# Layer norm of a feed-forward's first batch and its weight split, done inside the projection ahead of it

**Profiler page.** The page is one execution under the profiler, slowest core; times in us unless marked ns, Lnnn a source line. Parts: engine busy times, 40 slices in busy tenths (PEclk is TensorE's granted clock), DMA queues, the critical chain, the costliest instruction groups (busy, mean ns, idle before and its releaser), DMA issues. The chain is left out here.

```text
span 1232.8 us, 22275 instructions
## 1 busy us (share of the span) xinstructions
PE 1142.6 (93%) x7502; PEld 909.3 (74%) x7502; DVE 925.4 (75%) x2124; ACT 764.5 (62%) x1405; POOL 635.7 (52%) x1078
## 2 busy tenths in 40 slices
PE   6899999987697799999999999999999999999768
PEld 4443444334574689999999999999999999999646
DVE  5677877773725788888888888888888888888452
ACT  3256566665243677676776777777677676767323
POOL 4010400000440687777777687687777778667520
PEclk9799999999798999999999999999999999999889
DMA  5333333320302011110210201211111210111020
GB/s 166 52 47 47 50 47 53 45 31 1 119 1 73 17 45 45 65 46 31 80 45 32 80 31 46 78 33 46 65 46 42 68 46 31 46 37 40 16 68 1
DMA packets 23448, 60.50 MB, mean 49 GB/s; under 512 B 3367, under 2 KB 8359, under 8 KB 22183
## 3 DMA queue, kind: packets, MB, share of 16 engines
q1 hardware_dynamic: 23335, 59.07, 18.4%
HBM read 44.67 MB, written 2.33 MB: 38 GB/s over the span
## 5 line engine op out<-in xcount | busy, mean ns | idle before, releaser
L1651 DVE SCALAR_TENSOR_TENSOR l_conv<-l_proj_q,par,l_conv 128x511 f32<-128x511 f32 (+2 forms) x192 | 142.4, 742 | 114.3 <-ACT l_conv L1567 112.0
L676 DVE TENSOR_REDUCE a_neg_max<-a_scores 128x1 f32<-128x512 f32 x240 | 154.2, 684 | 59.6 <-PE a_scores L414 59.5
L595 ACT ACTIVATE a_probs<-a_scores_t 128x1024 f32<-128x1024 f32 x128 | 130.1, 1025 | 84.4 <-PE a_scores_t L432 84.2
L1573 ACT ACTIVATE l_conv<-l_conv,par 128x512 f32<-128x512 f32 x128 | 92.5, 723 | 90.2 <-DVE l_conv L1651 90.2
L1393 POOL TENSOR_TENSOR l_k_tok<-l_normed,k_norm 128x384 f32<-128x384 f32 x64 | 64.9, 1014 | 158.3 <-ACT l_normed L1584 158.3
L1651 DVE SCALAR_TENSOR_TENSOR l_conv<-l_proj_k,par,l_conv 128x511 f32<-128x511 f32 (+2 forms) x192 | 142.8, 744 | 4.6
L1584 ACT ACTIVATE l_normed<-l_turn_q,l_shift,l_scale 128x128 f32<-128x128 f32 x256 | 96.5, 458 | 26.1 <-POOL l_shift L1385 26.0
L1383 POOL TENSOR_TENSOR l_scale<-l_small,l_minus_half 128x8 f32<-128x8 f32 x64 | 105.2, 1644 | 5.0
L1584 ACT ACTIVATE l_normed<-l_turn_k,l_shift,l_scale 128x128 f32<-128x128 f32 x256 | 97.4, 482 | 0.0
L414 PE MATMUL a_scores<-a_stack 48*128 48x512 f32 x240 | 76.8, 441 | 15.7 <-DVE a_neg_max L676 12.6
L1527 PE MATMUL l_outp<-l_masked,l_values 128*128 128x128 f32 x512 | 89.5, 277 | 0.9 <-DVE x_tok L1679 0.9
(11 more groups left out here) (317 smaller groups left out, 3495.4 us busy)
## 6 DMA issues: line engine op xcount, KB each, us to landing
l_keep<-keep_rows SPq DMA_DIRECT2D x64, 448.0 KB, 3.5
a_stack<-a_dense SPq DMA_DIRECT2D x90, 128.0 KB, 5.1
head_raw<-w_heads SPq DMA_DIRECT2D x8, 1024.0 KB, 6.7
x_tok<-x SPq DMA_DIRECT2D x4, 512.0 KB, 7.8
wo_raw<-w_o SPq DMA_DIRECT2D x1, 2048.0 KB, 10.6
out<-x_tok SPq DMA_DIRECT2D x1, 1920.0 KB
a_stack<-a_max_rows_t SPq DMA_DIRECT2D x64, 4.0 KB
ctx_tok<-w_qkv SPq DMA_DIRECT2D x1, 768.0 KB, 6.2
```

What stands on the lines that cost most here:

```text
L595: act.activation(probs[:, n % 2, 2 * half:2 * half + 2, :], scores_t[half][:], ACT.Exp, scale=SOFT_SCALE).then_inc(probs_done, 1)
L676: dve.tensor_reduce(neg_max[:, g % 2, at:at + 1], max_bank(g, j), AX.X, ALU.max, negate=True).then_inc(max_done, 1)
L1573: act.activation(conv[:, w, m, :], conv[:, w, m, :], ACT.Silu, bias=par[:, h, 2 * TAPS + w:2 * TAPS + w + 1]).then_inc(act_sem[w], 1)
L1651: ins = dve.scalar_tensor_tensor(conv[:, w, m, s:], proj[w][:, 0:SEQ - s], par[:, h, tap:tap + 1], conv[:, w, m, s:], ALU.mult, ALU.add)
```

**Starting point.**

| | us |
|---|---|
| median of three executions | 1235.08 |
| profiled execution | 1234.63 |
| its span, from first to last instruction | 1232.8 |
| TensorE matmul busy in the span | 1142.6 |
| VectorE busy | 925.4 |
| ScalarE busy | 764.5 |
| GpSimd busy | 635.7 |
| `project_context`, first transpose to last addition | 299.28 to 316.65 |
| TensorE idle from its last matmul there to the first of the feed-forward | 7.1 |
| normalisation of one batch on VectorE (4 tiles) | 1.34 |
| low part of `w_in` on VectorE | 0.71 |

**Computes.**

```python
x = x + softmax_attention(layernorm(x)) @ Wproj.T + bproj   # x: 4 x 512 x 256, float32
x = x + ffn(layernorm(x))        # the stage that the change touches
x = x + gated_linear_attention(layernorm(x))
x = x + ffn(layernorm(x))

def layernorm(x): return (x - mean(x)) / sqrt(var(x) + 1e-5)

def ffn(x):                      # W1, W3, W2: 256 x 256, Wr: 8 x 256
    route_probs = softmax(x @ Wr.T)
    routes_k, indices_k = top_k(route_probs, 2)
    gates = routes_k / sum(routes_k)
    h = silu(silu(x @ W1.T) @ W3.T) @ W2.T
    out = zeros_like(x)          # rows 0 to 7 alone receive something
    for k in range(2):
        out = out.at[indices_k[:, k]].add(gates[:, k:k+1] * h)
    return out
```

**Patch.** The raw `w_in` is loaded with the attention's other weights, ahead of the attention. `project_context` splits it, takes the statistics of batches 0 and 1, and normalises, transposes and splits batch 0, with the transposes between the last two halves of the projection. The feed-forward starts at the router of batch 0. The layer norms share one set of tiles: in the attention the buffer of normalised tiles has two turns instead of one, and the linear attention's `conv` lies in the same memory. The last feed-forward keeps its order.

```diff
@@ def layer_norm
-def layer_norm(nc, ctx, semaphore, tag, x_tok, ident, xn_hi, xn_lo, xt, tiles, group, depth=2):
+def layer_norm(nc, ctx, semaphore, tag, x_tok, ident, xn_hi, xn_lo, xt, tiles, group, depth=2, shared=None):
...
+    stats, mean_var, var_eps, rstd, minus_half, xn = shared or (
+        sb("stats", [P, tiles, 6]), sb("mean_var", [P, tiles, 2]), sb("var_eps", [P, tiles]), sb("rstd", [P, tiles]),
+        sb("minus_half", [P, group]), sb("xn", [P, depth, group, D]))
@@ def softmax_attention
-        ln = layer_norm(nc, ctx, semaphore, "a", x_tok, ident, xn_hi, xn_lo, xt, NT, TPB, 1)
+        ln = layer_norm(nc, ctx, semaphore, "a", x_tok, ident, xn_hi, xn_lo, xt, NT, TPB, 2, norm_tiles)
@@ def project_context, TensorE
                 for half in range(2):
                     n = 2 * b + half
+                    if n == 2 * NB - 1:
+                        pe.wait_ge(lo_done, KD * (NB - 1))
+                        ln.transpose(pe, 0, turned[0])
@@ def project_context, ScalarE
                 for k in range(KD):
                     act.activation(ctx_hi[:, b % 2, k, :], turned[b % 2][k][:], ACT.Copy).then_inc(hi_done, 1)
+                if b == 0:
+                    act.activation(w_in_hi[:], w_in_raw[:], ACT.Copy).then_inc(w_in_hi_done, 1)
+            ln.high_parts(act, 0, turned[0])
+
+        @block.gpsimd
+        def _(pool):
+            ln.constants(pool)
+            for g in range(2):
+                ln.deviations(pool, g)
@@ def project_context, VectorE
                     dve.tensor_tensor(x_tok[:, t:t + 2, :], acc[n % 4][:], x_tok[:, t:t + 2, :],
                                       ALU.add).then_inc(added, 1)
+                if b == 0:
+                    dve.wait_ge(added, 2)
+                    ln.statistics(dve, 0)
+                elif b == 1:
+                    dve.wait_ge(w_in_hi_done, 1)
+                    dve.tensor_tensor(w_in_lo[:], w_in_raw[:], f32(w_in_hi[:]), ALU.subtract).then_inc(w_in_lo_done, 1)
+                    ln.normalise(dve, 0)
+                elif b == 2:
+                    dve.wait_ge(added, 4)
+                    ln.statistics(dve, 1)
+            ln.low_parts(dve, 0, turned[0])
@@ def norm_and_ffn
+        counted, done = (2, 1) if ln else (0, 0)
...
             if ahead:
-                sp.dma_start(w_in_raw[:], w_in).then_inc(w_loaded, 16)
                 ahead.load(sp)
...
-            ln.constants(pool)
-            for g in range(NB):
+            if counted == 0:
+                ln.constants(pool)
+            for g in range(counted, NB):
                 ln.deviations(pool, g)
...
-            ln.transpose(pe, 0)
-            if ahead:
-                pe.wait_ge(w_lo_ready, 1)
+            if done == 0:
+                ln.transpose(pe, 0, xt)
             router(0)
-            ln.transpose(pe, 1)
+            ln.transpose(pe, 1, xt)
...
-            if ahead:
-                act.wait_ge(w_loaded, 16)
-                act.activation(w_in_hi[:], w_in_raw[:], ACT.Copy).then_inc(w_hi_ready, 1)
-            ln.high_parts(act, 0)
+            if done == 0:
+                ln.high_parts(act, 0, xt)
...
-            for g in range(NB):
+            for g in range(counted, 2):
+                ln.statistics(dve, g)
+            for g in range(done, NB):
                 ln.normalise(dve, g)
-                if g >= 1:
-                    ln.low_parts(dve, g - 1)
-                if g + 2 < NB:
-                    ln.statistics(dve, g + 2)
-            ln.low_parts(dve, NB - 1)
+                if g >= done + 1:
+                    ln.low_parts(dve, g - 1, xt)
+                if g - done + 2 < NB:
+                    ln.statistics(dve, g - done + 2)
+            ln.low_parts(dve, NB - 1, xt)
@@ def linear_attention
-        conv = sb("conv", [P, 2, 2, SEQ])
+        conv = norm_tiles[-1][:].rearrange("p a t d -> p (a t d)").rearrange("p (a b s) -> p a b s", a=2, b=2)
@@ def build
-            loads = ((proj_w[:], w_proj), (bias_rows[:], b_proj.to_broadcast([P, D])), (ffn[3][:], w_out),
+            w_in_raw = sb("w_in_raw", [P, KD, D + NE], scope=first)
+            loads = ((w_in_raw[:], w_in), (proj_w[:], w_proj), (bias_rows[:], b_proj.to_broadcast([P, D])), (ffn[3][:], w_out),
```

More of the change, by code:

```diff
@@ L58 @@
     pass
-def layer_norm(nc, ctx, semaphore, tag, x_tok, ident, xn_hi, xn_lo, xt, tiles, group, depth=2):
-    cols, turns = group * P, len(xt)
+def layer_norm(nc, ctx, semaphore, tag, x_tok, ident, xn_hi, xn_lo, xt, tiles, group, depth=2, shared=None):
+    cols, turns = group * P, len(xt) if xt else 1
     def sb(name, shape):
         return ctx.enter_context(nc.sbuf_tensor(f"ln_{name}_{tag}", shape, F32))
[L69 to L74, removed]
+    stats, mean_var, var_eps, rstd, minus_half, xn = shared or (
+        sb("stats", [P, tiles, 6]), sb("mean_var", [P, tiles, 2]), sb("var_eps", [P, tiles]), sb("rstd", [P, tiles]),
+        sb("minus_half", [P, group]), sb("xn", [P, depth, group, D]))
     stats_done, aggregated, half_set, eps_added, rstd_ready, normed, transposed, hi_done, lo_done = (
@@ L124, in low, with transpose @@
         dve.tensor_tensor(xn_lo[:, k, c], bank, f32(xn_hi[:, k, c]), ALU.subtract).then_inc(lo_done, 1)
-    def transpose(pe, g):
+    def transpose(pe, g, banks=None):
+        banks = banks or xt[g % turns]
         if g >= turns:
@@ L131, in transpose, with high_parts, low_parts @@
             for k in range(KD):
-                last = pe.transpose(xt[g % turns][k][:, t * P:(t + 1) * P], xn[:, g % depth, t, k * P:(k + 1) * P], ident[:])
+                last = pe.transpose(banks[k][:, t * P:(t + 1) * P], xn[:, g % depth, t, k * P:(k + 1) * P], ident[:])
                 if t == group - 1:
                     last.then_inc(transposed, 1)
-    def high_parts(act, g):
+    def high_parts(act, g, banks=None):
         for k in range(KD):
-            high(act, g, k, xt[g % turns][k][:])
-    def low_parts(dve, g):
+            high(act, g, k, (banks or xt[g % turns])[k][:])
+    def low_parts(dve, g, banks=None):
         for k in range(KD):
-            low(dve, g, k, xt[g % turns][k][:])
+            low(dve, g, k, (banks or xt[g % turns])[k][:])
     steps = Steps()
@@ L149, in layer_norm, with softmax_attention @@
     return steps
-def softmax_attention(nc, semaphore, x, w_qkv, w_stack, loads, bias_rows, x_tok, xn_hi, xn_lo, ident, ctx_tok):
+def softmax_attention(nc, semaphore, x, w_qkv, w_stack, loads, bias_rows, x_tok, xn_hi, xn_lo, ident, ctx_tok, norm_tiles):
     groups = NB * KD
@@ L752, in _, with project_context @@
             normalise(groups * quads - 1)
-def project_context(nc, semaphore, w, ctx_tok, ident, x_tok):
+def project_context(nc, semaphore, w, ctx_tok, ident, x_tok, ln, w_in):
     with ExitStack() as ctx:
@@ L762, in project_context @@
         acc = [ctx.enter_context(nc.psum_tensor(f"p_acc{i}", [P, 2, D], F32)) for i in range(4)]
+        w_in_raw, w_in_hi, w_in_lo = w_in
+        w_in_hi_done, w_in_lo_done = (semaphore(s) for s in ("p_w_in_hi_done", "p_w_in_lo_done"))
         w_hi_ready, w_lo_ready, turned_done, hi_done, lo_done, acc_done, added = (
@@ L828, in _, with norm_and_ffn @@
                                       ALU.add).then_inc(added, 1)
-def norm_and_ffn(nc, semaphore, tag, weights, xn_hi, xn_lo, ident, x_tok, w_in=None, ahead=None, out=None):
+                if b == 0:
[9 more added lines that the diff above has]
+            ln.low_parts(dve, 0, turned[0])
+def norm_and_ffn(nc, semaphore, tag, weights, xn_hi, xn_lo, ident, x_tok, norm_tiles, ln=None, ahead=None, out=None):
     w_in_hi, w_in_lo, w3, w2 = weights
@@ L846, in sem @@
             return semaphore(f"f_{name}_{tag}")
-        w_in_raw = sb("w_in_raw", [P, KD, D + NE])
         hidden_t = sb("hidden_t", [P, KD, NB * SEQ])
@@ L868, in norm_and_ffn @@
         summed_t = sb("summed_t", [P, KD, NE])
-        xt = [[psum(f"xt{k}", [P, SEQ]) for k in range(KD)]]
+        xt = [psum(f"xt{k}", [P, SEQ]) for k in range(KD)]
         up = [psum(f"up{i}", [P, SEQ]) for i in range(2)]
@@ L876, in norm_and_ffn @@
         tail = turned[:, NT * NE:].rearrange("p (k e) -> p k e", e=NE)
-        ln = layer_norm(nc, ctx, semaphore, tag, x_tok, ident, xn_hi, xn_lo, xt, NT, TPB)
-        names = ("w_loaded", "rank_set", "w_hi_ready", "w_lo_ready", "router_done", "router_read", "logits_done", "route",
+        counted, done = (2, 1) if ln else (0, 0)
+        ln = ln or layer_norm(nc, ctx, semaphore, tag, x_tok, ident, xn_hi, xn_lo, None, NT, TPB, 2, norm_tiles)
+        names = ("rank_set", "router_done", "router_read", "logits_done", "route",
                  "gap_ready", "ratio_ready", "gates_ready", "up_done", "up_read", "mid_done", "mid_read", "acc_done",
                  "summed_ready", "tail_done", "tail_read", "rows_done", "rows_added", "stored", "slots_set", "fold_ready")
-        (w_loaded, rank_set, w_hi_ready, w_lo_ready, router_done, router_read, logits_done, route,
```

(39 more changed lines are left out.)

**Effect.** Change in run time: -0.45%.

The changed kernel takes 1229.36 us, median of nine (1226.67 to 1232.87), against 1234.86 us of nine executions of the kernel before (1233.41 to 1237.14). The ratio is 0.9955, 95% interval 0.9939 to 0.9970: 5.5 us faster. The profiled execution took 1229.36 us.

A forecast was written before the change was run, and what follows sets the result against it. TensorE was taken to wait for VectorE between the context's projection and the feed-forward's first matmuls; 7.7 us earlier, plus 2 for clock, less some 2 and 0.3, left 7.2: 1235.1 - 7.2 = 1227.9, predicted 1228.0 us, range 1225.4 to 1231.3.

The forecast's parts named there:

- The first router product: Feed-forward's start: it begins at 320.5 instead of 328.17, 7.7 us earlier.
- The projection ends 3.7 us later: End of the context's projection: VectorE's added work and eight transposes end it near 320.3, some 3.6 us later.
- the eight transposes: TensorE in the projection: the eight added transposes lengthen the stage by 1.0 us.
- the low parts: VectorE in the projection: the low parts moved there take 1.3 us.
- a wait of 1.2: Projection: weight split and normalisation push the last context low parts to about 312.8, so TensorE waits 1.2 us.
- Full clock after the gap: First router product: runs probably at full clock, which gains 2 us more by the second transposes.
- VectorE gives 2 us back: Feed-forward: second batch's low parts wait behind the third's normalisation, losing some 2 us; second upper matmuls start near 330.5.
- The third router waits 0.3 us more: Feed-forward, third batch: its router product waits 0.3 us more; after that TensorE is nearly always busy.
- The way to no gain: Attention: doubled buffer lets GpSimd collide with VectorE, 7.5 us for three groups; 1237.4 us with clock loss; no separate chance.
- The rival's other term: Remaining 2.5 us gap: the clock falls there and costs 2 us more.

**Why the prediction was right, and where it was not.**

**The main cause.** Ahead of the feed-forward's first products TensorE stood idle for 7.14 and then 3.15 us, because the weights' load and split and the first batch's layer norm ran on the DMA queues, VectorE, ScalarE and GpSimd with nothing for TensorE to do. In the kernel before, ScalarE waited for the transfer of the weights and VectorE for ScalarE, ahead of the first normalisation:

```profile
319.73 0.64 ACT L1001 ACTIVATE w_in_hi<-f_w_in_raw_b 128x528 fp32r<-128x528 f32 x1 [8.43 <-DMA f_w_in_raw_b<-w_in]
320.40 0.71 DVE L1035 TENSOR_TENSOR w_in_lo<-f_w_in_raw_b,w_in_hi 128x528 fp32r<-128x528 f32 x1 [1.75 <-ACT w_in_hi L1001]
```

The change does both inside the projection or ahead of it. The first router product starts 7.53 us earlier (320.64 instead of 328.17; the forecast was 7.7), and 5.3 us are left when the middle layer starts. Both halves are needed: with the weights' load and split moved alone the kernel took 1232.34 us, with the layer norm moved alone 1232.16 us, and with both 1229.36 us, against 1234.8 without. The stage from the context's first transpose to the first middle matmul, 44.38 us long before, is 2.87, 2.43 and 5.63 us shorter, so the two gains nearly add up.

**The projection ends 3.7 us later: right in sum, not in its terms.** The forecast was that VectorE's added work and eight transposes end the projection 3.6 us later, at 320.3 us, and it did end at 320.3 (316.65 before). Of that, about 0.9 us is the eight transposes (forecast 1.0) and 1.2 the low parts (forecast 1.3). At the last context low parts TensorE was idle for 0.50 us, where the forecast had a wait of 1.2; the products behind them came some 0.8 us later for it. Instead the attention ended 0.3 us later, and the first additions came 0.6 us later in the stage, since the context's first sixteen transposes took 3.19 us where they took 1.94 before: the granted clock from 299 to 303 us was 0.64 and 1.00 before, though TensorE had been busy for 5.71 of the 9 us ahead at a granted clock of 1.00 in both traces. That the sum came out is chance. With only the weights moved these transposes took 1.94 us. With only the layer norm moved, with GpSimd's memsets and weight splits held until VectorE had normalised all batches, and with 14 extra transposes behind the projection, they took 3.47, 3.59 and 3.29. One trace of each cannot tell chance from a cause, so this stays open.

**Full clock after the gap: wrong, and without effect.** The forecast was full clock for the first router products, with 2 us gained by it. They ran at a granted clock of 0.50, at a pitch of 0.43 us instead of 0.23, after a gap of 2.25 us. With GpSimd held back the same gap of 2.25 us was followed by full clock. With 14 extra transposes in the gap the products ran at full clock too, and the second router product still came 9.29 us after the projection's last addition, as with half clock (9.30). It waits for VectorE's low parts. By the Trainium skill, "TensorE: Matmul & The Clock Gate", section "What's actually happening", the clock's activity window runs freely, so the point at which the clock changes varies with where in it the work falls; two traces with the same gap and different clocks agree with that.

**VectorE gives 2 us back: right in the date.** The second batch's upper matmuls were forecast at 330.5 and came at 330.40. VectorE normalises the third batch before it takes the low parts of the second. TensorE waited for these low parts for 0.35 us at half clock and for 1.87 us in both traces at full clock. So some 1.5 us that full clock gains are spent in waiting for VectorE: the forecast's 2 us of gain and 2 us of loss cancel at either clock.

**The third router waits 0.3 us more: this is the step that was wrong.** It waited 2.16 us. The fourth batch's normalisation stands on VectorE ahead of the third batch's low parts, and it ran beside GpSimd's memsets and head-weight splits: 3.60 us instead of 1.38. In the kernel before it had the same collision, at 3.84 us, and it cost TensorE nothing: the low parts behind it waited 0.76 us more for ScalarE.

```profile
338.85 1.29 DVE L124 TENSOR_TENSOR xn_lo<-f_xt_b,xn_hi 128x512 fp32r<-128x512 f32 x2 [0.76 <-ACT xn_hi L119]
```

The forecast named these 3.84 us, but priced such a collision in the attention only and gave the feed-forward none. With GpSimd held until the normalisation was over, it took 1.38 us, TensorE waited 0.1 us for the third batch's low parts, and the stage was 1.91 us shorter, 7.5 us in all against the forecast's 7.2. The kernel then took 1228.13 us, near to the forecast of 1228.0. That the stage's loss is this collision is shown by the trace; the medians alone (1228.13 and 1229.36) are too near to each other, and the spans of the two traces differ by 0.6 us only, since part of the lead is lost again behind the feed-forward. By the Trainium skill, "GPSIMD Engine Reference", section 1, GpSimd shares its SBUF interfaces with VectorE, with contention for 2-port modes or two SBUF inputs. The subtraction behind the normalisation, which reads PSUM and one tensor from SBUF, took 1.27 us beside the same GpSimd work, and that agrees. The normalisation reads one tensor from SBUF and was slowed, which fits if it runs in a 2-port mode; no run here shows in which mode it runs.

**The way to no gain: it did not come.** By that rival GpSimd was to run ahead in the attention with the doubled buffer and collide with VectorE there, at 7.5 us for three groups. GpSimd's three normalisations of the attention take 4.86, 4.85 and 4.85 us in both traces and start 0.07, 0.97 and 0.94 us earlier in the changed kernel, and the projection's first transposes start at 299.28 us before and 299.59 after. The rival's other term, a clock that falls in the remaining gap, did come, but cost nothing that lasted.

**What to carry to other kernels.**

Where a stage opens with a chain of small steps on other engines, the stage ahead often has room for it. Count what the chain costs there in the order of that engine's queue, and move the load it also depends on: here either half alone gave about half the gain. Then follow the freed time to the next few waits. An engine that starts earlier meets other work beside it, and a collision that was hidden behind another wait can come to light: GpSimd's memsets and weight splits took back 1.9 of 7.5 us.

**What the runs showed of the hardware.**

- A VectorE `tensor_scalar` from SBUF to SBUF over 128x256, the fourth batch's normalisation, took 409 to 412 ns with GpSimd held back and 714 to 1460 ns beside GpSimd's memsets and splits of 128x512. Beside GpSimd's power over 128x4 four of them took 1.35 us in the kernel before, as usual. `tensor_tensor` with one input in PSUM was not slowed: 1.27 us for two of 128x512.
- After the same gap of 2.25 us on TensorE the granted clock was 0.50 in one trace and 1.00 in another. A forecast to a microsecond should not rest on either.
- The same kernel's executions spread by 6.2 us, and the fastest ones had a higher mean clock than the slowest (0.982 at a span of 1225.0, 0.976 at 1231.1).
